# A graph-convolution kernel: which of two DMA queues loads which 32-partition quadrant of a tile

## The chip, the cores and the metric

The kernel runs on one core of a Trainium2 chip. The metric is device time in microseconds of one execution; the lower the better. The kernel before takes 1285.0 us (median of three runs, 1284.71 to 1285.19).

The core has five engines with an instruction stream each: TensorE (PE, with its weight loads shown as PEld), VectorE (DVE), ScalarE (ACT), GpSimd (POOL) and SyncE (SP). DMAs in this kernel are issued by SP and by ACT. The profile calls SP's DMA queue q1 and ACT's queue q10; both hand their packets to the same 16 DMA engines.

## The reference

The inputs are x (8192 x 128), adj (8192 x 8192, float32, 256 MB) and a weight W (128 x 128).

```python
h = jnp.maximum(_layernorm(x, axis=-1), 0.0)
A_hat = adj + jnp.eye(adj.shape[0], dtype=adj.dtype)
d_inv_sqrt = jnp.sum(A_hat, axis=1) ** (-0.5)
A_norm = d_inv_sqrt[:, None] * A_hat * d_inv_sqrt[None, :]
out = A_norm @ (h @ W.T)
return x + jax.nn.relu(out)
```

The scale of a column of A_hat is known only when the row of the same number has been summed in full, so some parts of adj are read once for the sums and once more for the product.

## The kernel before, in words

**Tiles.** The 8192 nodes are dealt into 16 strips of 512 nodes. A strip is four groups of rows 2048 apart, and the columns are dealt out in the same way, so that the column quarter q of a tile lies 2048 columns from the next. The matrix is thus a 16 x 16 grid of blocks. A `Run` (line 36) is a strip's stretch of up to four neighbouring blocks and is fetched in four or more loads. `Plan` (line 60) simulates the engines with fixed costs once, on the host, and writes down one `timeline` of events; every engine walks that list and does the events that are its own.

**Two kinds of load.** A run that is `kept` is multiplied; in this text its loads are called near loads, as in the code's name `near_sums`. There are 328 of them. A near load fills one of the five `raw` buffers (`RAW = 5`): its 128 partitions are four quadrants of 32, and quadrant q holds the 32 rows of column quarter q. `load_quadrants` (line 464) issues one DMA for each quadrant: 32 partitions, four stretches on each, 128 packets of 512 bytes times the run's width in blocks (2048 bytes at width 4, 1536 at width 3). SP issues two of the four DMAs and ACT the other two. A run that is not kept is only summed; `load_rows` (line 471) fetches it in single DMAs over all 128 partitions, all on SP. These are called far loads.

**What is done with a load.** A near load's four DMAs add 16 each to one semaphore of its buffer, and whoever uses the load waits for all 64 (`raw_there`, line 450). On the diagonal GpSimd adds the identity (line 560). DVE transposes the blocks in 32 x 32 squares into a `pool` of 13 block homes (line 662). ACT, and DVE where the plan says so, sums the rows (lines 613 and 669). TensorE multiplies a transposed block by the scaled features `S` into one of seven PSUM banks (line 759), once the block's column degree is known. At the end of a strip the sum is projected by W, passed through relu, added to x and stored (lines 717 to 784, 633, 586, 534).

**What sets the order.** A buffer is filled again only when the load five before it has been summed and transposed: `raw_free` (line 455). SP and ACT both pass through this wait, each at its own place in its stream, and then issue their two DMAs one after the other. Each queue works in the order of issue. Apart from the far loads, SP's queue also carries the reloads of x for the end (line 529) and the stores (line 534); the first reading of x is split between SP and ACT by quadrant (lines 522 and 603).

Of the kernel before, what the change touches and what calls it, by code (L numbers as in the profile page):

```python
# [321 lines left out]
def gcn_kernel(nc, x, adj, w, out):  # L322
# [15 lines left out]
    with ctx:  # L338
# [111 lines left out]
        def raw_there(eng, n):  # L450
            eng.wait_ge(raw_in[n % RAW], 16 * NQ * (n // RAW + 1))
            if n in eye_no:
                eng.wait_ge(eye_added, eye_no[n])

        def raw_free(eng, n):
            m = n - RAW
            if m in act_no:
                eng.wait_ge(act_summed, act_no[m])
            if m in dve_no:
                eng.wait_ge(dve_summed, dve_no[m])  # L460
            if m in turn_no:
                eng.wait_ge(turned, turn_no[m])

        def load_quadrants(eng, n, quadrants):
            run, part = loads[n]
            first, past = run.first * P, (run.first + run.width) * P
            for q in quadrants:
                to = raw[n % RAW][Q * q:Q * (q + 1), 0:run.elements].rearrange("r (u e) -> r u e", u=SUB)
                eng.dma_start(to, adj_v[run.strip, part, q][:, :, first:past]).then_inc(raw_in[n % RAW], 16)  # L469

        def load_rows(eng, n):
            run, part = loads[n]
            a, q, together = part
            first, past = run.first * P, (run.first + run.width) * P
            to = raw[n % RAW][:, 0:run.elements].rearrange("p (q e) -> p q e", q=together)
            eng.dma_start(to, adj_rows[run.strip, a][:, q:q + together, first:past]).then_inc(raw_in[n % RAW], 16 * NQ)

        def rows_of(n):
            run = loads[n][0]
            return raw[n % RAW][:, 0:run.elements].rearrange("p (u e) -> p u e", u=run.splits)  # L480

        def sum_home(n):

            run, part = loads[n]
            if run.kept:
                return near_sums[:, run.strip % KEEP, run.number, SUB * part:SUB * (part + 1)]
            a, q, together = part
            return far_sums[:, run.strip % 2, a, q // together * run.splits:(q // together + 1) * run.splits]
# [4 lines left out]
        def nodes_in(eng, to, g, signal, quadrants):  # L493
            for q in quadrants:
                eng.dma_start(to[Q * q:Q * (q + 1)], x_v[g, q]).then_inc(signal, 16)  # L495
# [12 lines left out]
        @block.sync  # L508
        def _(sp):
            sp.dma_start(w_rows, w[:, :]).then_inc(w_in, 16)  # L510
            fins = stores = 0
            for e in timeline:
                if e[0] == "fetch":
                    raw_free(sp, e[1])
                    if loads[e[1]][0].kept:
                        load_quadrants(sp, e[1], (0, 1))
                    else:
                        load_rows(sp, e[1])
                elif e[0] == "x":
                    if e[1] >= 1:  # L520
                        sp.wait_ge(h_ready, e[1])
                    nodes_in(sp, xg, e[1], x_in, (0, 1))
                elif e[0] == "again_x":
                    if fins == 0:
                        sp.wait_ge(h_ready, G)
                        sp.wait_ge(degree_ready, G)
                    if fins >= 2:
                        sp.wait_ge(stored[fins % 2], 16 * NQ * (fins // 2))
                    nodes_in(sp, x_out[fins % 2], e[1], x_out_in[fins % 2], range(NQ))
                    fins += 1  # L530
                elif e[0] == "store":
                    sp.wait_ge(fin_ready, stores + 1)
                    for q in range(NQ):
                        sp.dma_start(out_v[e[1], q], x_out[stores % 2][Q * q:Q * (q + 1)]).then_inc(  # L534
                            stored[stores % 2], 16)
                    stores += 1
            for r in range(2):
                sp.wait_ge(stored[r], 16 * NQ * ((G + 1 - r) // 2))
# [52 lines left out]
        @block.scalar  # L591
        def _(act):
            act.wait_ge(wT_made, 1)
            nc.scalar.copy(wT[:], aux[:, 0:P]).then_inc(wT_ready, 1)
            sums = fins = 0
            for e in timeline:
                if e[0] == "fetch" and loads[e[1]][0].kept:
                    raw_free(act, e[1])
                    load_quadrants(act, e[1], (2, 3))
                elif e[0] == "x":  # L600
                    if e[1] >= 1:
                        act.wait_ge(h_ready, e[1])
                    nodes_in(act, xg, e[1], x_in, (2, 3))
                elif e[0] == "sum" and e[2] is not None:
                    n, u = e[1:]
                    run, part = loads[n]
                    raw_there(act, n)
                    if run.strip >= (KEEP if run.kept else 2):
                        act.wait_ge(degree_ready, run.strip - (KEEP if run.kept else 2) + 1)
                    sums += 1  # L610
                    if sums > 2:
                        act.wait_ge(act_summed, sums - 2)
                    nc.scalar.activation(junk[sums % 2][:, 0:run.elements // run.splits], rows_of(n)[:, u], ACT.Copy,  # L613
                                         accum_out=sum_home(n)[:, u:u + 1]).then_inc(act_summed, 1)
                elif e[0] == "park":
                    s = plan.sessions[e[1]]
                    act.wait_ge(multiplied, s["end"] + 1)
                    nc.scalar.copy(parked[:, parked_rows.index(s["row"]), :],
                                   acc[s["bank"]][:]).then_inc(parked_ready, 1)
                elif e[0] == "hidden":  # L620
                    g = e[1]
                    act.wait_ge(shift_ready, g + 1)
                    for s in range(SUB):
                        last = nc.scalar.activation(S[:, g, s, :], xg[:, s, :], ACT.Relu, bias=shift[:, s:s + 1],  # L624
                                                    scale=rstd[:, s:s + 1])
                    last.then_inc(h_ready, 1)
                elif e[0] == "finish":
                    i = e[1]
                    act.wait_ge(projected, fins + 1)
                    if fins >= 1:  # L630
                        act.wait_ge(fin_ready, fins)
                    for s in range(SUB):
                        last = nc.scalar.activation(fin[:, s, :], aux[:, s * D:(s + 1) * D], ACT.Relu,  # L633
                                                    scale=factor[:, i, s:s + 1])
                    last.then_inc(relu_ready, 1)
                    fins += 1
# [164 lines left out]
```

## Time and profile before

| | |
|---|---|
| time, median of three runs | 1285.0 us |
| the profiled execution | 1292.72 us, its span 1290.9 us |
| mean granted TensorE clock | 0.890 |
| PE busy | 968.7 us (75%) |
| DVE busy | 754.3 us (58%) |
| ACT busy | 652.8 us (50%) |
| DMA traffic | 363.74 MB, mean 282 GB/s |

The span runs from the first to the last instruction; the rest of the time of an execution lies around it. Busy shares are means over stages with different limits. The DMA share of a stretch is the time that its packets took, summed and divided by the stretch and by 16 engines; since two packets of one engine can overlap by their ends, it reads a little over 1 where the engines never rest. GB/s is what they moved in that stretch.

### The profile page before, as it was taken

The numbers are of one execution on the slowest core, as the hardware profiler recorded it, in microseconds if no ns is written. First come the engines' busy times: TensorE is split into PE (matmuls) and PEld (weight loads), VectorE is DVE, ScalarE is ACT, GpSimd is POOL, SyncE is SP. The second block draws the span as 40 slices with busy tenths as digits, with TensorE's granted clock in tenths as the row PEclk, the third lists the DMA queues.
The fourth block names the chain that finished last, engine by engine and source line by source line (L and its number), as shares of the span: only waits on it lengthen the run. The fifth ranks groups of instructions, "written<-read, shape, count | busy, mean of one in ns | idle before, by whom it ended". The sixth has DMA issues, their size and how long they took to land. (4 is left out here: it accounts for less than half of the span.)

```text
span 1290.9 us, 11966 instructions
## 1 busy us (share of the span) xinstructions
PE 968.7 (75%) x2305; PEld 426.3 (33%) x2305; DVE 754.3 (58%) x1097; ACT 652.8 (51%) x2098; POOL 129.3 (10%) x343
## 2 busy tenths in 40 slices
PE   0203549999553699976679985977999799978897
PEld 0001224444221244432234432433444344434443
DVE  1431547877255488845668867457776676655620
ACT  7878966665676666675467643175401521101001
POOL 0211200000121100021110020121000201101011
PEclk9957679999776899987799987988999899988999
DMA  9999999999979999999999997897999999999942
GB/s 368 368 327 382 361 307 302 304 290 298 342 277 281 323 290 298 296 304 257 280 274 306 305 314 229 246 279 203 263 315 271 242 290 278 229 259 253 285 116 57
DMA packets 243163, 363.74 MB, mean 282 GB/s; under 512 B 25873, under 2 KB 161169, under 8 KB 243089
## 3 DMA queue, kind: packets, MB, share of 16 engines
q1 hardware_dynamic: 144016, 226.62, 59.3%
q10 hardware_dynamic: 99072, 136.36, 38.2%
q14 instruction: 56, 0.45, 0.1%
q8 instruction: 19, 0.31, 0.1%
HBM read 358.68 MB, written 4.19 MB: 281 GB/s over the span
## 5 line engine op out<-in xcount | busy, mean ns | idle before, releaser
L759 PE MATMUL acc<-pool,S 128*128 128x512 f32 x2048 | 948.7, 624 | 220.3 <-DVE pool L662 186.3
L662 DVE STREAM_TRANSPOSE pool<-raw 128x512 f32<-128x512 f32 (+2 forms) x780 | 619.9, 848 | 352.5 <-DMA raw<-adj 149.8
L759 PEld LDWEIGHTS acc<-pool,S 128*128 128x128 f32 x2048 | 405.7, 201 | 741.4 <-issue 705.4
L613 ACT ACTIVATE fin<-raw 128x384 bf16<-128x384 f32 (+8 forms) x488 | 286.9, 588 | 336.7 <-POOL raw L560 124.4
L613 ACT ACTIVATE total<-raw 128x384 bf16<-128x384 f32 (+8 forms) x488 | 285.5, 585 | 74.1 <-ACT fin L613 40.2
L560 POOL TENSOR_TENSOR raw<-raw,ident 128x32 f32<-128x32 f32 x256 | 56.2, 251 | 774.2 <-DMA raw<-adj 774.2
L633 ACT ACTIVATE fin<-aux,factor 128x128 f32<-128x128 f32 x64 | 18.3, 368 | 196.3 <-DVE pool L662 100.9
L613 ACT ACTIVATION_READ_ACCUMULATOR total<-raw 128x1 f32 x488 | 91.0, 186 | 0.0
L613 ACT ACTIVATION_READ_ACCUMULATOR fin<-raw 128x1 f32 x488 | 91.0, 186 | 0.0
L669 DVE TENSOR_REDUCE near_sums<-raw 128x4 f32<-128x1536 f32 (+3 forms) x38 | 56.5, 1490 | 11.9 <-POOL raw L560 9.5
L774 PE MATMUL aux<-near_sum,same_row 128*32 128x4 f32 x128 | 4.1, 190 | 71.7 <-DVE near_sum L706 71.7
L669 DVE TENSOR_REDUCE far_sums<-raw 128x2 f32<-128x1536 f32 (+5 forms) x8 | 13.8, 1720 | 51.3 <-DMA raw<-adj 51.3
L624 ACT ACTIVATE S<-xg,shift,rstd 128x128 f32<-128x128 f32 x64 | 26.1, 479 | 23.6 <-POOL shift L571 22.6
L729 DVE TENSOR_TENSOR total<-acc,parked 128x512 f32<-128x512 f32 x16 | 10.7, 669 | 45.6 <-PE acc L759 35.8
L784 PE MATMUL aux<-wT,total 128*128 128x128 f32 x128 | 20.6, 312 | 21.3 <-DVE total L729 12.3
L576 POOL TENSOR_TENSOR factor<-degree,minus_half 128x4 f32<-128x4 f32 x16 | 16.3, 1018 | 156.3 <-DVE degree L711 156.3
L774 PEld LDWEIGHTS aux<-near_sum,same_row 128*32 128x32 f32 x128 | 2.7, 118 | 83.8 <-DVE near_sum L706 79.2
L784 PEld LDWEIGHTS aux<-wT,total 128*128 128x128 f32 x128 | 19.0, 220 | 30.3 <-DVE total L729 16.6
L676 DVE BATCH_NORM_STATS2 stats<-xg 128x6 f32<-128x128 f32 x64 | 13.9, 279 | 21.0 <-DMA xg<-x 21.0
L717 DVE TENSOR_TENSOR parked<-acc,parked 128x512 f32<-128x512 f32 x37 | 24.3, 656 | 0.0
L586 POOL TENSOR_TENSOR xg<-fin,xg 128x512 f32<-128x512 f32 x8 | 10.1, 1266 | 114.0 <-DMA xg<-x 92.8
L568 POOL TENSOR_TENSOR rstd<-variance,minus_half 128x4 f32<-128x4 f32 x16 | 16.1, 1009 | 36.3 <-DVE variance L684 36.3
(24 smaller groups left out, 70.5 us busy)
## 6 DMA issues: line engine op xcount, KB each, us to landing
raw<-adj SPq DMA_DIRECT2D x252, 256.0 KB
raw<-adj ACTq DMA_DIRECT2D x248, 256.0 KB
raw<-adj SPq DMA_DIRECT2D x296, 192.0 KB
raw<-adj ACTq DMA_DIRECT2D x296, 192.0 KB
raw<-adj SPq DMA_DIRECT2D x28, 768.0 KB
raw<-adj SPq DMA_DIRECT2D x24, 640.0 KB
raw<-adj SPq DMA_DIRECT2D x12, 1024.0 KB
raw<-adj SPq DMA_DIRECT2D x16, 704.0 KB
```

The source lines that it names most:

```text
L560: last = nc.gpsimd.tensor_tensor(out=tile, in0=tile, in1=ident[:, Q * a:Q * (a + 1)], op=ALU.add)
L568: nc.gpsimd.tensor_tensor(out=rstd[:], in0=variance[:], in1=minus_half[:], op=ALU.pow).then_inc(rstd_ready, 1)
L576: nc.gpsimd.tensor_tensor(out=factor[:, g, :], in0=degree[:, g, :], in1=minus_half[:], op=ALU.pow).then_inc(factor_ready, 1)
L613: nc.scalar.activation(junk[sums % 2][:, 0:run.elements // run.splits], rows_of(n)[:, u], ACT.Copy, accum_out=sum_home(n)[:, u:u + 1]).the ...
L624: last = nc.scalar.activation(S[:, g, s, :], xg[:, s, :], ACT.Relu, bias=shift[:, s:s + 1], scale=rstd[:, s:s + 1])
L633: last = nc.scalar.activation(fin[:, s, :], aux[:, s * D:(s + 1) * D], ACT.Relu, scale=factor[:, i, s:s + 1])
L662: last = nc.vector.transpose(to, of)
L669: nc.vector.tensor_reduce(sum_home(n), rows_of(n), AXX, ALU.add).then_inc(dve_summed, 1)
L676: last = nc.vector.bn_stats(stats[:, s, :], xg[:, s, :])
L717: nc.vector.tensor_tensor(out=home, in0=acc[s["bank"]][:], in1=home, op=ALU.add).then_inc(merged_ready, 1)
L759: last = nc.tensor.matmul(acc[s["bank"]][:], S[:, j, t, :], pool_t[:, SUB * home + t].rearrange("p m r -> p (m r)"), start=k == s["begin"] ...
L784: last = nc.tensor.matmul(aux[:, s * D:(s + 1) * D], total[:, s * P:(s + 1) * P], wT[:], start=True, stop=True)
```

## The change

SP issues the DMAs of quadrants 0 and 2 of each near load, and ACT those of quadrants 1 and 3. Before, SP had 0 and 1 and ACT 2 and 3. The number of DMAs, their shapes, their sizes, the semaphores and the waits are the same. The far loads and the reads of x and the stores are untouched.

```diff
                     if loads[e[1]][0].kept:
-                        load_quadrants(sp, e[1], (0, 1))
+                        load_quadrants(sp, e[1], (0, 2))
                     else:
                         load_rows(sp, e[1])
...
                 if e[0] == "fetch" and loads[e[1]][0].kept:
                     raw_free(act, e[1])
-                    load_quadrants(act, e[1], (2, 3))
+                    load_quadrants(act, e[1], (1, 3))
```

## Rows read from the trace of the kernel before

**Rows 1.** Windows: us, busy us by engine, clock, DMA share, GB/s; whole stages.

```profile
core 0: us, PE busy (x) PEld busy (x) DVE busy (x) ACT busy (x) POOL busy (x), PEclk, DMA share, GB/s
...
200.00:300.00 100.00, 97.93 (x227) 42.30 (x227) 80.43 (x88) 65.58 (x238) 0.00 (x0) 1.00 1.09 293
...
800.00:900.00 100.00, 79.05 (x186) 33.68 (x187) 63.49 (x122) 48.71 (x181) 15.85 (x43) 0.85 0.85 243
...
1200.00:1291.00 91.00, 78.92 (x225) 38.87 (x223) 30.76 (x45) 9.20 (x32) 10.12 (x8) 0.94 0.57 147
...
0.00:1200.00 1200.00, 889.77 (x2082) 387.39 (x2083) 723.58 (x1052) 643.59 (x2066) 119.20 (x335) 0.89 1.01 292
```

**Rows 2.** Waits of SP's queue: who waited for whom, total us, times, longest.

```profile
SPq L469 <- ACT total L613: 267.6, 163, 5.7
SPq L462 <- DVE pool L662: 266.0, 151, 15.2
SPq L469 <- DVE pool L662: 129.9, 59, 9.1
```

**Rows 3.** DMA queues of the whole span: packets, MB, share of 16 engines' span.

```profile
q1 hardware_dynamic: 144016, 226.62, 59.3%
q10 hardware_dynamic: 99072, 136.36, 38.2%
```

**Rows 4.** Windows of short stretches, columns as in the first group.

```profile
26.00:33.00 7.00, 0.00 (x0) 0.00 (x0) 0.00 (x0) 5.66 (x14) 0.00 (x0) 1.00 1.01 418
455.00:475.00 20.00, 20.00 (x48) 8.86 (x47) 15.56 (x25) 13.43 (x49) 0.00 (x0) 1.00 1.09 297
...
736.00:746.00 10.00, 10.00 (x25) 4.47 (x24) 8.22 (x10) 3.39 (x14) 0.00 (x0) 1.00 1.06 351
989.60:993.00 3.40, 3.40 (x9) 1.51 (x8) 0.31 (x1) 1.44 (x5) 0.88 (x4) 1.00 1.07 208
1135.80:1143.80 8.00, 8.00 (x20) 3.58 (x19) 5.40 (x9) 0.00 (x0) 1.18 (x1) 1.00 1.08 212
1200.40:1204.60 4.20, 4.20 (x17) 2.40 (x16) 1.83 (x3) 0.00 (x0) 0.00 (x0) 1.00 1.07 208
1073.80:1075.80 2.00, 2.00 (x5) 0.96 (x4) 2.00 (x4) 0.00 (x0) 0.00 (x0) 0.70 1.08 213
```

**Rows 5.** DMA queues from 455 to 475 us: packets, MB, share of the stretch.

```profile
q1 hardware_dynamic: 2176, 2.97, 54.4%
q10 hardware_dynamic: 2169, 2.96, 54.1%
```

**Rows 6.** DMA queues from 1135.8 to 1143.8 us, the only line.

```profile
q1 hardware_dynamic: 925, 1.69, 107.5%
```

**Rows 7.** DMA queues from 1073.8 to 1075.8 us.

```profile
q10 hardware_dynamic: 229, 0.43, 107.8%
```

**Rows 8.** DMA queues from 652.2 to 655.8 us, a far load; the only line.

```profile
q1 hardware_dynamic: 847, 1.28, 106.2%
```

**Rows 9.** Timeline of issues of L469 by SP and ACT from 904.5 us.

```profile
904.83 2.51 SPq L469 DMA_DIRECT2D raw<-adj  x4
...
904.84 0.85 ACTq L469 DMA_DIRECT2D raw<-adj  x2
```

**Rows 10.** DMA queues from 905.7 to 906.5 us, the only line.

```profile
q1 hardware_dynamic: 37, 0.06, 43.2%
```

**Rows 11.** DMA queues from 906.5 to 907.2 us.

```profile
q1 hardware_dynamic: 105, 0.14, 56.1%
q10 hardware_dynamic: 69, 0.10, 41.7%
```

## The prediction

> **What bounds the kernel now.** I read the windows by stage first, then the waits of SP's queue, then the DMA queues as a whole and in short stretches. The windows show the 16 DMA engines taken up nearly without a rest: over the first 1200 us the DMA share is 1.01, and it reads 1.07 to 1.09 in stretches without any pause [rows 1, 4]. So some 7% of these 1200 us, about 80 us, is all the rest that they have; it lies in stretches such as 800 to 900 us (0.85), and the last 91 us hold little traffic (0.57). TensorE is as full in places (97.93 of 100 us from 200 us on), but over the whole it has 1200 - 889.77 = 310 us idle in the first 1200, and DVE and ACT more. SP's queue waits in a ring: for the sums and the transposes that free a buffer [rows 2]. With five buffers, a load that lands later is freed later, and the next issue moves by as much. I therefore take a microsecond more of transfer for a microsecond more of time, less what the 80 us of rest swallow.
>
> The near loads are the larger part of the traffic. ACT's queue carries half of them and hardly anything else: 136.36 MB in 38.2% of the span, 493 us of all 16 engines, 276.6 GB/s [rows 3]. SP's half is the same bytes, so the near loads take about 986 us.
>
> **What the rate of a near load hangs on.** The short stretches differ in one thing [rows 4]. With SP's and ACT's near packets side by side, in equal numbers (2176 and 2169 [rows 5]), the rate is 297 GB/s, and 351 in a good stretch. Where one queue is alone with near loads it is 208 to 213 GB/s, at a DMA share of 1.07 or 1.08: the engines are never without a packet, each packet just takes longer. That holds for SP alone, which then moves quadrants 0 and 1 [rows 6], and for ACT alone, with 2 and 3 [rows 7]. It isn't a limit of one queue: a far load over 128 partitions, on SP alone, runs at 418 GB/s with long packets, and one of three blocks, with packets as long as those of a near load of width 3, moved 1.28 MB in 3.6 us, 355 GB/s [rows 4, 8].
>
> So a DMA on 32 partitions, a quarter of them, gets about half of what 128 get (210 of 418). A quadrant reaches half of the ways into the tile, and four quadrants must share two halves. SP's quadrants beside ACT's run at 297 to 351, so 0 and 1 don't lie in the half of 2 and 3: 0 shares with 1, and 2 shares with 3. The Trainium skill, "SBUF — State Buffer", section "Door 1: The DMA port swizzle", has the same grouping: partitions 0 to 63 reach the eight ports that 0 to 31 reach, and 64 to 127 the eight others. Before the change the two queues are thus always on different halves, whatever their places in a load.
>
> **The change, part by part.** It removes and adds no instruction, no byte and no wait; 656 DMAs on each queue stay, and who waits for all 64 counts of a load doesn't care which quadrant came last. What it moves is the partner. SP now brings 0 (first half), then 2 (second); ACT brings 1 (first half), then 3 (second). When both queues are at the same place of a load, first DMA beside first or second beside second, they meet in one half; when they are one DMA apart, they are in different halves as before.
>
> How often they meet follows from their places. Both issue at the same moment, 904.83 and 904.84 us [rows 9]. On empty queues SP's packets come first: 37 of them before the first of ACT's [rows 10], and in the next 0.7 us 105 to ACT's 69 [rows 11], a lead of 37 to 37 + 36 = 73 packets. A DMA has 128. Later the queues take turns packet by packet [rows 5], so the lead stays. The share of packets that meet in one half is then between 1 - 73/128 = 0.43 and 1 - 37/128 = 0.71. I take the middle, 0.57: neither row is nearer to a steady state, and both leads come from fresh starts only, while a far load queued ahead of SP's part can give any lead.
>
> The price of meeting isn't in a row of the kernel before, since there it never happens. From below: nothing, if the two quadrants don't hinder each other. From above: the rate of one queue alone, 210 GB/s, which is what one half gives however many queues feed it. I take 210, because the engines were never idle there and a second queue in the same half brings no way that the first lacked.
>
> The sum, for the profiled execution:
> - The near loads' mean rate of 276.6 is a mix of 297 (both queues) and 210 (one alone): 297 - x(297 - 210) = 276.6 gives x = 0.23. So some 755 us have both queues, 224 MB, and 231 us have one.
> - After: 0.57 of the 224 MB at 210 and 0.43 at 297 GB/s: 608 + 324 = 932 us, 177 us more than 755.
> - The stretches with one queue alone keep their 210: all 16 engines work through a DMA together, so they stand in one half at a time there as well.
> - The 80 us of rest take up some of it. Between none and all I take half, 40 us: part of the rest is latency between a landing and the next issue, which stays.
> - 1292.7 + 177 - 40 = 1430. The profiled execution is 7.7 us above the median of the runs, so 1423 us.
>
> Nothing else comes late instead: with transfers slower by a fifth, the 310 us that TensorE is idle grow, and ACT's sums wait more. The ends: a share of 0.43 with all the rest used, 458 + 430 - 755 - 80 = 53 us, 1338; a share of 0.71 and nothing swallowed, 757 + 219 - 755 = 221 us, 1506.
>
> A rule speaks against all this. The Trainium skill, "DMA: Bandwidth & Descriptors", section "Rules for kernel authors", says of two transfers to disjoint partition halves "Don't bother — they serialize". By it the pairing would be without worth and the time would stay at 1285. The trace disagrees: 297 to 351 GB/s for two halves against 208 to 213 for one [rows 4].
>
> **The rivals.**
>
> *No change.* The 210 GB/s may be a limit on one queue's DMAs of 32 partitions, not on a half: then any two queues side by side reach 297, and the change only renames partners. For it: no row has quadrant 0 beside 1. Against it: packets of the same length from the same queue run at 355 when they are spread over 128 partitions [rows 8], and a DMA of either kind keeps all 16 engines busy. Time 1285.
>
> *Faster.* A queue that is alone now passes from one half to the other within each load. If the DMA engines that share a way fall out of step by a DMA's worth of packets, eight on each engine, one stands in the first half while its neighbour is in the second, and one queue alone gets 297 instead of 210: 231 us become 163, 68 us less, and the meeting of two queues is dissolved in the same way. Time 1217. It decides from the point where neighbours drift by eight packets. Against it: in 8.0 us with SP alone the rate stayed at 212 [rows 4, 6], and nothing there shows that one engine runs ahead; a fair share of a way keeps both slow.
>
> *In step.* If SP's lead is lost, every pair of packets meets: 224 MB at 210 take 1066 us, 311 more, 1596 us at the most. The leads of rows 10 and 11 speak against it.
>
> **How the numbers follow.** Meeting in part, as worked out: 0.78. In step: 0.06. No change: 0.09. Faster: 0.07. The likeliest gives 1423 us. Its own ends are 1338 and 1506; a lead that far loads set otherwise, or a price between the two bounds, widens that downwards more than upwards, so the range is 1300 to 1530 and leaves out the no-change and faster cases and most of the in-step one. A measurement of this kernel tells 0.2%, some 2.6 us, from no change: faster 0.07, same 0.09, slower 0.84.
>
> **What would show it.** In the changed kernel the DMA share should stay near 1.07 while the rate in stretches with both queues falls from about 297 towards 240; near packets on q1 and q10 should take longer, so that q10's 38.2% of the old span becomes more microseconds for the same 136.36 MB. TensorE's busy time at full clock stays, its idle time grows. The far loads keep 418 GB/s. If both-queue stretches still show 297, the price of meeting is wrong; if they fall to 210, the share is; if the rate falls but the time doesn't, the ring of buffers had more slack than the DMA share shows. A single queue alone above 210 would speak for engines out of step.

## The result, and the profile after

The changed kernel takes 1460.05 us (median of 4 runs, 1448.32 to 1474.87) beside 1285.1 us before: 1.131 times as long, 95% interval 1.127 to 1.136, by which it is some 169 us more. The profiled execution of the changed kernel took 1474.87 us, the top of its runs, with a span of 1473.1 us; the rows below are about 1% longer than the usual execution's.

Windows of the changed kernel, columns as in [rows 1]:

```profile
505.00:525.00 20.00, 11.47 (x24) 5.12 (x24) 13.32 (x20) 11.69 (x42) 0.00 (x0) 0.74 1.10 242
560.00:580.00 20.00, 15.82 (x37) 6.64 (x36) 13.97 (x22) 11.69 (x43) 0.00 (x0) 1.00 1.10 249
...
1309.80:1317.20 7.40, 7.40 (x18) 3.23 (x17) 5.15 (x9) 0.00 (x0) 1.24 (x1) 1.00 1.07 238
1103.80:1106.00 2.20, 2.20 (x7) 0.98 (x6) 2.20 (x4) 0.00 (x0) 0.00 (x0) 1.00 1.07 235
0.00:1200.00 1200.00, 777.08 (x1727) 329.42 (x1728) 630.88 (x898) 628.90 (x1998) 102.21 (x307) 0.86 1.03 257
```

The first two lines are stretches with near loads on both queues. The DMA engines are as full as before (1.10 beside 1.09), but move 242 and 249 GB/s where 297 stood [rows 4]. In the same 1200 us TensorE did 1727 matmuls where it had done 2082 [rows 1]. The third line is SP alone, the fourth ACT alone with 16 packets of SP's: 238 and 235 GB/s, more than the 208 to 213 of before [rows 4]. A far load runs as before: from 26 to 33 us the rate is 420 GB/s where it was 418.

The DMA queues of the whole span, as in [rows 3]:

```profile
q1 hardware_dynamic: 144016, 226.62, 59.3%
q10 hardware_dynamic: 99072, 136.36, 41.1%
```

Packets and bytes are those of before; only their time has grown. ACT's queue went from 38.2% of 1290.9 us to 41.1% of 1473.1 us, from 493 to 605 us. That is 136.36 MB / 605 us = 225 GB/s, from 276.6. These are microseconds of packets, not of the span: two packets that overlap count twice.

What SP's queue waits for, and whom the engines wait for, longest of each (total us, times, longest):

```profile
SPq L462 <- DVE pool L662: 451.7, 203, 20.7
...
PE acc L759 <- DVE pool L662: 288.5, 42, 39.3
DVE pool L662 <- DMA raw<-adj: 256.2, 149, 19.0
ACT fin L613 <- DMA raw<-adj: 208.7, 140, 7.2
```

DVE and ACT wait longer for landings, and TensorE for DVE; the last three lines were 186.3, 149.8 and 109.3 us before. The wait of SP for the transposes grew from 266.0 us [rows 2] to 451.7 us; it is the ring of five buffers seen from the other end: what lands later is freed later. TensorE's busy time went from 968.7 to 998.6 us, at a mean granted clock of 0.866 where it had been 0.890.

### The profile page after: what moved, and what is told of

Read it like the earlier page. It is cut to its first block and busy times, and to the rows that moved or that the text cites. A ratio compares the mean times of both kernels' runs of the same rounds, so it can differ in the third digit from the quotient of the medians.

```text
span 1473.1 us, 11966 instructions
## 1 busy us (share of the span) xinstructions
PE 998.6 (68%) x2305; PEld 435.2 (30%) x2305; DVE 757.9 (51%) x1097; ACT 659.1 (45%) x2098; POOL 129.2 (9%) x343
## 3 DMA queue, kind: packets, MB, share of 16 engines
q10 hardware_dynamic: 99072, 136.36, 41.1%
## 5 line engine op out<-in xcount | busy, mean ns | idle before, releaser
L759 PE MATMUL acc<-pool,S 128*128 128x512 f32 x2048 | 977.3, 638 | 333.6 <-DVE pool L662 288.5
L759 PEld LDWEIGHTS acc<-pool,S 128*128 128x128 f32 x2048 | 414.1, 206 | 875.0 <-issue 827.2
```

What stands on the lines that cost most here:

```text
L759: last = nc.tensor.matmul(acc[s["bank"]][:], S[:, j, t, :], pool_t[:, SUB * home + t].rearrange("p m r -> p (m r)"), start=k == s["begin"] ...
```

## The experiments

The ratios are to runs of the kernel before that were taken beside it on the same chip.

**Which side decides, the tile or HBM.** Four kernels change the pairing in other ways. Two of them swap the column quarters that quadrants 1 and 2 read, with everything else as it is, so that partitions and HBM addresses can be told apart; these two compute another product than the reference.

The order on ACT alone:

```diff
-                    load_quadrants(act, e[1], (2, 3))
+                    load_quadrants(act, e[1], (3, 2))
```

> SP keeps quadrants 0, 1 and ACT issues 3, 2 instead of 2, 3. Theory of the halves (0 shares its ways into the tile with 1, 2 with 3): the queues stay on different halves at every lead, so the time stays at 1285 us, within 0.3%. Theory of the columns (the two column quarters read side by side decide; 8 KB apart is bad, 16 KB good): 0 beside 3 and 1 beside 2 are 24 and 8 KB apart where before it was 16 and 16, so roughly half of the change's loss, some 1370 us. Theory of the queue (each queue is slowed by changing halves within a load): 1285 us.

Measured: ratio 1.000, interval 0.9965 to 1.0035. The partner in the other half doesn't matter, and the theory of the columns, with 1370 us, falls.

The columns as in the changed kernel, the partitions as before:

```diff
-                eng.dma_start(to, adj_v[run.strip, part, q][:, :, first:past])...
+                eng.dma_start(to, adj_v[run.strip, part, (0, 2, 1, 3)[q]][:, :, first:past])...
```

> The partitions are issued as before (SP 0, 1; ACT 2, 3), but the near loads of quadrants 1 and 2 read each other's column quarter, so the addresses in HBM come in the pairing and order of the changed kernel; the product is then not the reference's. Theory of the halves: 1285 us. Theory of the columns: as the changed kernel, about 1454 us.

Measured: ratio 0.999, 0.996 to 1.002. And the partitions as in the changed kernel with the columns as before, by the same edit on top of the change:

> The partitions are issued as in the changed kernel (SP 0, 2; ACT 1, 3), while quadrants 1 and 2 read each other's column quarter, so the HBM addresses come in the pairing and order of the kernel before; the product is then not the reference's. Theory of the halves: as the changed kernel, about 1454 us. Theory of the columns: 1285 us.

Measured: ratio 1.121, 1.111 to 1.130; its interval meets the changed kernel's, 1.127 to 1.136. The HBM side is out: the loss follows the partitions that the two queues write side by side.

**Whether the place in the load decides.** ACT's two quadrants of the changed kernel in the other order:

```diff
-                    load_quadrants(act, e[1], (1, 3))
+                    load_quadrants(act, e[1], (3, 1))
```

> SP 0, 2 and ACT 3, 1. Theory of the halves with SP ahead by about half a DMA: queues at the same place of a load are now on different halves and queues one DMA apart meet, so the share that meets goes from about 0.57 to 0.43; scaled from the changed kernel's +169 us that is about +127, some 1412 us. If the two queues really stood at the same place (no lead): nothing meets, 1285 us or less, and the changed kernel would have met always. If a queue is slowed by changing halves within a load, whatever its partner: the same as the changed kernel, about 1454 us.

Measured: ratio 1.082, 1.075 to 1.089, 1395.66 us. So the loss isn't only that of a queue that passes between the halves, as ACT's does here just as often, and the queues don't stand at the same place. Where the one kernel meets, the other doesn't. If the loss went by the share that meets and by nothing else, 0.131 + 0.082 = 0.213 of 1285 us, 274 us, would be the price of meeting always, and the changed kernel would have 0.131 / 0.213 = 0.62 of it.

The traces let the share be counted without that assumption. A DMA ends with 16 packets of 4 bytes, so each queue's place can be followed DMA by DMA. Of the time with near loads on both queues, the two were in the same half for some 0.63 in the changed kernel, 0.58 in its repetition below, 0.61 with the columns as before, and 0.36 in the crossed kernel. The count is good to some 0.05, since the engines don't all end a DMA at one moment.

**The rates by themselves.** A kernel with nothing but loads of width 4, 18 DMAs a queue in each of eleven stages; each stage begins when the last has landed:

```python
STAGES = (((0,), ()), ((0,), (1,)), ((0,), (2,)), ((0,), (3,)), ((1,), (2,)), ((2,), (3,)),
          ((0, 1), (2, 3)), ((0, 2), (1, 3)), ((0, 2), (3, 1)), ((0, 1), ()), ((0, 2), ()))
```

> Nothing but loads: eleven stages of 18 DMAs for each queue that takes part, each on 32 partitions with 2048-byte packets as near loads of width 4, no computation, the output is a copy of x. Stages by SP's and ACT's quadrants, and GB/s expected by the theory of the halves: 0 alone 210; 0 beside 1 210; 0 beside 2, 0 beside 3 and 1 beside 2 300 to 350 each; 2 beside 3 210; 0,1 beside 2,3 (kernel before) 300 to 350; 0,2 beside 1,3 (changed) about 240, and 0,2 beside 3,1 (crossed) about 255, both by SP's lead; 0,1 alone 210; 0,2 alone 210 if the engines keep in step, above it if they don't. Theory of the queue (the 210 is a limit of one queue's DMAs on 32 partitions): all stages with two queues alike, 300 to 350, and all stages with one queue 210.

Windows of that kernel, inside the eleven stages in their order (us, GpSimd's busy time, clock, DMA share, GB/s):

```profile
8.00:22.00 14.00, 0.00 (x0) 1.00 1.07 199
35.00:65.00 30.00, 0.00 (x0) 1.00 1.07 209
84.00:100.00 16.00, 0.00 (x0) 1.00 1.06 356
114.00:130.00 16.00, 0.00 (x0) 1.00 1.06 349
145.00:160.00 15.00, 0.00 (x0) 1.00 1.06 348
175.00:205.00 30.00, 0.00 (x0) 1.00 1.07 211
224.00:240.00 16.00, 0.00 (x0) 1.00 1.06 362
254.00:280.00 26.00, 0.00 (x0) 1.00 1.07 226
297.00:320.00 23.00, 0.00 (x0) 1.00 1.06 262
333.00:345.00 12.00, 0.00 (x0) 1.00 1.07 211
356.00:368.00 12.00, 0.00 (x0) 1.00 1.07 240
```

The second and sixth lines are the price that no row of the kernel before had: quadrants 0 beside 1 and 2 beside 3 give 209 and 211 GB/s, about what one queue gives alone (199 and 211, first and tenth line). Pairs across the halves give 348 to 356. The theory of a limit on one queue, with all two-queue stages alike, falls. The order of before gives 362, that of the changed kernel 226, the crossed one 262. The last two lines are one queue alone: 0, 1 by turns 211, but 0, 2 by turns 240. The engines are not in step there: the 16 small packets that end a DMA start over 0.73 us, and a DMA takes 1.09 us. That this is what gives the 240 wasn't tried.

Meeting isn't the whole loss of the two dealings. A megabyte takes 2.76 us at 362 GB/s and 2.0 us more at 210. The order of the changed kernel takes 1.66 us more and the crossed one 1.05, which together is more than meeting always would cost. So two queues that change halves pay something besides the meeting; what that is stays open.

A fresh stage across the halves doesn't run at 356 at once; the third stage from its start:

```profile
74.20:77.80 3.60, 0.00 (x0) 1.00 0.90 240
77.80:81.40 3.60, 0.00 (x0) 1.00 1.06 278
```

**The lead between the queues.** The same kind of kernel, always SP 0, 2 beside ACT 1, 3, with a short DMA of 32 m packets ahead of one queue's first:

```python
STAGES = tuple(((0, 2), (1, 3), sp, act) for sp, act in ((0, 0), (1, 0), (2, 0), (3, 0), (4, 0), (6, 0), (8, 0),
                                                         (0, 1), (0, 2), (0, 4)))
```

> Loads only, as in the kernel of stages, always SP 0, 2 beside ACT 1, 3; the output is a copy of x. What differs between the ten stages is a short DMA of 32 m packets ahead of one queue's first: SP m = 0, 1, 2, 3, 4, 6, 8, then ACT m = 1, 2, 4. A full DMA is m = 4. Theory that the lead between the queues decides: with no extra 223 GB/s as measured in the kernel of stages; the rate rises with SP's extra up to a lead of one DMA (about m = 3), 270 GB/s or more there, and falls again to about 223 at m = 8 and 210 somewhat under it; ACT's m = 1 cancels SP's own start and gives the lowest rate, 208 to 212, m = 2 about 220, m = 4 about 260. Theory that pairing by order alone decides, or that the engines drift freely: all stages alike, within 5 GB/s of 223.

As forecasts of the single stages these failed in part: SP's m = 1 already gave what was expected at m = 3, m = 2 gave less than m = 1, and ACT's m = 1 did not cancel the lead. The lead isn't the natural one plus 32 m; that the short DMA costs its queue time of its own is a likely reason, not a shown one. But the lead can be read off the rows: what each queue has moved from a stage's start up to a moment in it. From some 7 us after the start it stays within about ten packets to the end of a stage, in all ten. A DMA leaves 144 packets there, 128 of data and 16 of 4 bytes; the short one leaves 32 m + 16. Stages SP m = 0, 1, 6 and ACT m = 1, each from its start to its middle (packets, MB, share):

```profile
q1 hardware_dynamic: 1448, 2.65, 51.7%
q10 hardware_dynamic: 1409, 2.59, 50.9%
...
q10 hardware_dynamic: 1415, 2.60, 50.2%
q1 hardware_dynamic: 1353, 2.45, 49.6%
...
q10 hardware_dynamic: 1334, 2.44, 50.8%
q1 hardware_dynamic: 1328, 2.42, 50.1%
...
q1 hardware_dynamic: 1338, 2.45, 52.2%
q10 hardware_dynamic: 1210, 2.19, 46.2%
```

and the rates in the last part of the same stretches, in the same order (columns as above):

```profile
10.00:25.00 15.00, 0.00 (x0) 1.00 1.07 225
55.00:65.00 10.00, 0.00 (x0) 1.00 1.07 286
...
205.00:220.00 15.00, 0.00 (x0) 1.00 1.07 233
295.00:305.00 10.00, 0.00 (x0) 1.00 1.06 276
```

| stage | packets q1 - q10, less the short DMA | place, in DMAs | share that meets | GB/s |
|---|---|---|---|---|
| SP m = 0 | 39 | 0.27 | 0.73 | 225 |
| SP m = 1 | -62 - 48 = -110 | -0.76 | 0.24 | 286 |
| SP m = 6 | -6 - 224 = -230 | -1.60 | 0.60 | 233 |
| ACT m = 1 | 128 + 48 = 176 | 1.22 | 0.22 | 276 |

The share that meets is the distance of the place from 1 or -1, which are the places with different halves. Read in the same way, five of the other six stages have shares of 0.31 to 0.38 at 252 to 287 GB/s, and the sixth, SP m = 8, has 0.60 at 239. So whichever queue was held back, shares up to 0.38 run at 252 to 287 GB/s and shares from 0.60 on at 225 to 239: the lead decides in the main. It is not all. Between 210 for meeting and 356 for not, shares of 0.73, 0.24, 0.60 and 0.22 would give 236, 305, 251 and 309, and each stage is 5 to 11% under that.

**The changed kernel once more.**

> The changed kernel once more, for its spread and for a profile near its usual time. Both theories: ratio to before 1.127 to 1.136 as measured; the rate with both queues near 240 GB/s in its profile, q10's packets about 1.2 times as long as before.

Measured: ratio 1.129, 1.124 to 1.135, and q10 again at 41.0% of a span of 1474.9 us. Its runs spread from 1443.22 to 1476.66 us.

**Two tries at the stretches with one queue alone,** both on top of the kernel before. First, every second far load on ACT:

```diff
-                    else:
+                    elif e[1] % 2 == 0:
                         load_rows(sp, e[1])
...
+                elif e[0] == "fetch" and e[1] % 2 == 1:
+                    raw_free(act, e[1])
+                    load_rows(act, e[1])
```

> The kernel before, but ACT issues every second far load, so that SP's queue isn't held up by all of them and the near loads of the two queues stay closer together. If the stretches with one queue alone (about 100 us at 210 GB/s) come from far loads ahead of SP's near loads, up to 100 x (1 - 210/297) = 29 us go: 1256 to 1285 us. If they come from SP's waits in the late stage (reloads and stores), nothing changes, 1285 us; if ACT's sums are held up by the waits ahead of its far loads, slower, up to 1310 us.

Measured: ratio 1.001, 0.998 to 1.005. No change. Then the reloads of x and the stores moved from SP's stream to GpSimd's, event by event:

```diff
-                elif e[0] == "again_x":
-                    ...
-                    nodes_in(sp, x_out[fins % 2], e[1], x_out_in[fins % 2], range(NQ))
...
-                elif e[0] == "store":
-                    sp.wait_ge(fin_ready, stores + 1)
...
+                elif e[0] == "again_x":
+                    ...
+                    nodes_in(pool, x_out[reads % 2], e[1], x_out_in[reads % 2], range(NQ))
+                elif e[0] == "store":
+                    pool.wait_ge(fin_ready, stores + 1)
```

> The kernel before, with the reloads of x and the stores issued by GpSimd instead of SP, so that SP's near loads don't stand behind a wait for a finished strip. If the stretches with one queue alone in the late stage (some 100 us at 210 GB/s) come from that wait, they go to 297 GB/s: up to 100 x (1 - 210/297) = 29 us, 1256 us, 1270 if half of it is hidden. If the late stage is bound by TensorE anyway, 1285 us, no change.

Measured: 1279.14 us, ratio 0.995, 0.992 to 0.998: a small gain, less than forecast, and the fastest of the kernels here. The stage from 1100 to 1200 us of the kernel before and of this one, in this order:

```profile
1100.00:1200.00 100.00, 84.45 (x228) 41.44 (x227) 54.28 (x84) 9.15 (x32) 10.13 (x8) 0.90 1.04 247
```

```profile
1100.00:1200.00 100.00, 89.20 (x246) 43.85 (x245) 59.07 (x94) 8.03 (x28) 39.32 (x63) 0.93 1.03 274
```

The transfers of the late stage did speed up, 247 to 274 GB/s; these two executions took 1292.72 and 1273.43 us, further apart than the medians, so a part of that may be chance. SP's wait at its near loads for the transposes grew, from 129.9 us [rows 2] to:

```profile
SPq L469 <- DVE pool L661: 202.3, 84, 12.9
```

So at least part of what SP no longer waited at the stores it then waited for buffers.

## Why the prediction was right, and where it wasn't

**The bound.** That the near loads' transfers set the time held. Counted in the traces as in the experiments, near loads are on both queues for some 840 us before, at 294 GB/s, and for some 1030 us after, at 239; counted more strictly, with both queues evenly at work, 772 and 944 us. So these stretches took 172 to 190 us more, and the span grew by 182 us.

**The grouping of the quadrants,** argued from the rates of one queue and of two, was shown: 209 and 211 GB/s within a half, 348 to 362 across. The port map of the Trainium skill ("SBUF — State Buffer", "Door 1: The DMA port swizzle") has the same grouping, and these rates agree with it. The rule of the Trainium skill on two disjoint halves ("DMA: Bandwidth & Descriptors", "Rules for kernel authors"), weighed in the prediction, doesn't hold for two queues here: 356 against 199 and 211 GB/s.

**The price of meeting,** taken at the upper bound, 210 GB/s, measured 209 and 211 for two queues that stay in one half. For queues that change halves it leaves out the 5 to 11% above.

**The share that meets,** 0.57 from two leads at fresh starts, was counted at 0.58 to 0.63, inside the 0.43 to 0.71 given. The working took a DMA for 128 packets, but its leads count the small packets too, of which a DMA has 16 more: the same leads over 144 give 0.49 to 0.74, the middle 0.62. That the lead stays while the queues take turns is what the ten stages show.

**The terms that were mis-sized.** The sum gave 1430 us for the profiled execution, which took 1474.87, and so 1423 for the median, which is 1460.05. One term is the rests, which were to swallow 40 us. The microseconds with less than 100 GB/s went only from 100 to 90, so some 10 were swallowed.

The other term is the stretches with one queue alone. The share x = 0.23 compares 276.6 GB/s, per microsecond of packets, with 297, per microsecond of a stretch at a DMA share of 1.09; in packets' time [rows 5] give 5.93 MB / 21.7 us = 273 GB/s, and no such share can be had from the two. The trace has one queue alone with near loads for some 30 to 60 us, not 231, and both for some 840, not 755. At the rates and the share of the working that is 177 x 840 / 755 = 197 us, 20 more. With both terms put right the sum is 1292.7 + 197 - 10 = 1480 us. That the 177 as it stands lies within the 172 to 190 measured is in part luck, since its 755 was too small.

**A step that missed:** "The stretches with one queue alone keep their 210". They rose to 235 and 238 GB/s, and alone, without computation, 240 against 211. The reason given, that the engines all stand in one half at a time, is thus only partly so. The faster rival had a true core there, but in 30 to 60 us it gains 60 us x (1 - 210/238) = 7 us at the most, and the meeting of two queues isn't dissolved with it. What lets the engines out of step so far and no further wasn't tried.

**The rivals.** No change by a limit on each queue: fell with 209 beside 356 GB/s for the same two queues. In step: fell with the crossed kernel at 1.082, which would have lost nothing, and with the share counted there, 0.36.

## What to carry to other kernels

When two queues load quarter-height tiles, look which partitions they write at the same moment, not which they write in all: quadrants 0 and 1 share one half of the ways, 2 and 3 the other. Give each queue a half of its own; then the order within a queue doesn't matter (1.000), while any dealing that changes halves within a queue makes the time hang on a lead that nobody sets. A DMA share near 1 says only that the engines have a packet in hand: read GB/s beside it, and compare a stretch with one queue and one with two.

## What the runs showed that had not been expected

Two queues on different halves need some 7 us from a fresh start to reach their rate: 240, then 278, then 356 GB/s in the loads-only kernel, at packets of the same length throughout. The other stages across the halves start in the same way. Starts on empty queues may be why stretches of the kernel before read 297 as well as 351; that link wasn't tried.

Which column quarters were read side by side, 8 or 16 KB apart in HBM, made no difference that could be measured (0.999, 0.996 to 1.002).
